# Moving POOL's tensor products to DVE, and two row scalings from DVE to ACT, in a recurrent block with a mixture of experts

## The edit

Five kinds of products move from POOL to DVE as new functions: the input gate times v, its product with beta, the gating of the mixture, the product with the recurrent output and the final sum. Two row scalings, of the normalised rows (`scale_x`) and of the first expert's rows (`weigh_first`), move from DVE to ACT. In DVE's period the convolutions of chunks 0 and 1 stand at the end of the period before and that of chunk 2 ahead of the low halves of v; ACT's high halves of v stand earlier too. POOL keeps the reciprocal root, the index copy and the gathers.

```diff
--- before.py
+++ after.py
@@ -978,6 +978,7 @@
         sg_ready, gh_hi_ready, n2_ready = sem("sg_ready"), sem("gh_hi_ready"), sem("n2_ready")
         x2_hi_ready, gelu2_done, gv_hi_ready = sem("x2_hi_ready"), sem("gelu2_done"), sem("gv_hi_ready")
 
+        ya_weighed = sem("ya_weighed")
         xr_ready, x_lo_ready, conv_done, v_lo_ready = sem("xr_ready"), sem("x_lo_ready_3"), sem("conv_done"), sem("v_lo_ready")
         om_ready, scan_done, gh_ready, gh_lo_ready = sem("om_ready"), sem("scan_done"), sem("gh_ready"), sem("gh_lo_ready")
         moe_ready, mlp_added, hawk_added, x2r_ready = sem("moe_ready"), sem("mlp_added"), sem("hawk_added"), sem("x2r_ready")
@@ -1230,6 +1231,22 @@
                         ins = act.activation(xT_hi[:, k], T_ps[:, k], ACT.Copy, scale=t["gamma1"][:, k:k + 1])
                     ins.then_inc(x_hi_ready, 1)
 
+            def scale_x(b):
+                if real(b):
+                    act.wait_ge(xn_in, 16 * (b + 1))
+                    room(act, x2_turned, b - 2)
+                    room(act, x_turned, b)
+                    for q in range(GROUP):
+                        ins = act.activation(scaled[:, q], xn_t[:, q], ACT.Copy, scale=t["r1"][:, ds(GROUP * b + q, 1)])
+                    ins.then_inc(xr_ready, 1)
+
+            def weigh_first(b):
+                if real(b):
+                    act.wait_ge(y_in[0], 16 * GROUP * (b + 1))
+                    for q in range(GROUP):
+                        ins = act.activation(ya[:, q], ya[:, q], ACT.Copy, scale=t["wts"][:, 0, ds(GROUP * b + q, 1)])
+                    ins.then_inc(ya_weighed, 1)
+
             def copy_v(b, chunks=range(KV)):
                 for c in chunks if real(b) else ():
                     act.wait_ge(in_done, 2 * KV * b + c + 1)
@@ -1327,19 +1344,23 @@
                 if real(p):
                     gelu_gate(p, par)
                 high_v(p, 0)
+                high_v(p, 1)
                 gelu(b, 0)
-                high_v(p, 1)
+                high_v(p, 2)
                 gelu(b, 1)
                 high_gv(b, 0)
                 if draining(p):
                     high_gh(p - 1)
-                high_v(p, 2)
                 gelu(b, 2)
                 high_gv(b, 1)
                 gelu(b, 3)
                 high_gv(b, 2)
                 high_gv(b, 3)
-                gates(p, range(0, KV))
+                gates(p, [0])
+                scale_x(p + 1)
+                gates(p, [1])
+                weigh_first(b)
+                gates(p, [2])
                 if not draining(p):
                     high_gh(p - 1)
                 high_x(p + 1)
@@ -1359,6 +1380,7 @@
                 gelu_gate(0, 0)
                 for c in range(KV):
                     high_v(0, c)
+                scale_x(1)
                 prepare(range(GATES, GATES + 2))
                 gates(0, [0])
                 high_x(1)
@@ -1373,6 +1395,7 @@
                 root(0)
 
             prepare(range(0, IN))
+            scale_x(0)
             high_x(0)
             prepare(range(IN, IN + 2))
             act.wait_ge(const_ready, 1)
@@ -1416,16 +1439,6 @@
                 ch.link(dve.scalar_tensor_tensor(poly[:], poly[:], 2.0, z[:], ALU.mult, ALU.add))
                 dve.tensor_scalar(t["log_rate"][:], poly[:], ALPHA_LOG_SCALE, None, ALU.mult).then_inc(rate_ready, 1)
 
-            def scale_x(b):
-                if real(b):
-                    dve.wait_ge(xn_in, 16 * (b + 1))
-                    room(dve, x2_turned, b - 2)
-                    room(dve, x_turned, b)
-                    for q in range(GROUP):
-                        ins = dve.tensor_scalar(scaled[:, q], xn_t[:, q], t["r1"][:, ds(GROUP * b + q, 1)],
-                                                None, ALU.mult)
-                    ins.then_inc(xr_ready, 1)
-
             def low(b, gamma, hi, lo, hi_ready, lo_ready, used, value):
 
                 dve.wait_ge(hi_ready, b + 1)
@@ -1457,11 +1470,8 @@
                     ins.then_inc(conv_done, 1)
 
             def mixture(b):
-                for n in range(2):
-                    dve.wait_ge(y_in[n], 16 * GROUP * (b + 1))
-                for q in range(GROUP):
-                    ins = dve.tensor_scalar(ya[:, q], ya[:, q], t["wts"][:, 0, ds(GROUP * b + q, 1)], None, ALU.mult)
-                ch.link(ins)
+                dve.wait_ge(ya_weighed, b + 1)
+                dve.wait_ge(y_in[1], 16 * GROUP * (b + 1))
                 for q in range(GROUP):
                     ins = dve.scalar_tensor_tensor(ya[:, q], yb[:, q], t["wts"][:, 1, ds(GROUP * b + q, 1)], ya[:, q],
                                                    ALU.mult, ALU.add)
@@ -1488,6 +1498,33 @@
                     dve.wait_ge(hawk_done, 2 * b + n + 1)
                     xs = x2[:, par, 2 * n:2 * n + 2].rearrange("p q d -> p (q d)")
                     dve.tensor_tensor(xs, O_ps[:, n], xs, ALU.add).then_inc(hawk_added, 1)
+
+            def admit(b):
+
+                for c in range(KV):
+                    dve.wait_ge(xg1_ready, KV * b + c + 1)
+                    dve.wait_ge(beta_ready, KV * b + c + 1)
+                    dve.tensor_tensor(inj[:, c], inj[:, c], beta_h[:, c], ALU.mult).then_inc(xg_ready, 1)
+
+            def input_gate(b):
+                if real(b):
+                    for c in range(KV):
+                        dve.wait_ge(sig_done, 2 * KV * b + KV + c + 1)
+                        dve.tensor_tensor(inj[:, c], inj[:, c], vc[:, c], ALU.mult).then_inc(xg1_ready, 1)
+
+            def gate_mixture(b):
+                if real(b):
+                    dve.wait_ge(sg_ready, b + 1)
+                    dve.tensor_tensor(mix[:], mix[:], ya[:], ALU.mult).then_inc(gated, 1)
+
+            def finish_out(b, par):
+                if real(b):
+                    dve.wait_ge(gated, b + 1)
+                    dve.wait_ge(mlp_added, 2 * b + 2)
+                    dve.tensor_tensor(mix[:], mix[:], x2[:, par], ALU.mult).then_inc(out_mult, 1)
+                    dve.wait_ge(out_mult, b + 1)
+                    dve.wait_ge(x_in, 16 * (b + 1))
+                    dve.tensor_tensor(mix[:], mix[:], x_t[:], ALU.add).then_inc(out_done, 1)
 
             def recur(b, par):
                 for c in range(KV):
@@ -1536,46 +1573,50 @@
                 convolve(0, 0, 2)
                 low_v(0, 1)
                 low_v(0, 2)
-                scale_x(1)
                 prepare(range(GATES, GATES + 2))
                 low_x(1)
                 prepare(range(GATES + 2, GATES + 4))
                 rates()
                 prepare(range(GATES + 4, BATCHES))
+                input_gate(0)
                 one_minus(0)
                 convolve(1, 1, 0)
+                convolve(1, 1, 1)
 
             def period(p, par):
                 b = p - 2
-                convolve(p, par, 1)
                 if real(b):
                     low(b, t["gamma2"], x2T_hi, x2T_lo, x2_hi_ready, x2_lo_ready, grow_done, 2 * KG * b)
                 if real(p - 3):
                     add_mlp(p - 3, 1 - par)
+                convolve(p, par, 2)
                 low_v(p, 0)
-                convolve(p, par, 2)
+                low_v(p, 1)
                 multiply(b, 0)
-                low_v(p, 1)
+                low_v(p, 2)
+                if real(p - 1):
+                    admit(p - 1)
                 multiply(b, 1)
                 low_gv(b, 0)
                 if draining(p):
                     recur(p - 1, 1 - par)
                     low_gh(p - 1)
-                low_v(p, 2)
                 multiply(b, 2)
                 low_gv(b, 1)
                 multiply(b, 3)
+                finish_out(p - 3, 1 - par)
                 low_gv(b, 2)
                 low_gv(b, 3)
-                scale_x(p + 1)
                 if real(p - 1) and not draining(p):
                     recur(p - 1, 1 - par)
                     low_gh(p - 1)
                 if real(b):
                     mixture(b)
                 low_x(p + 1)
+                input_gate(p)
                 if real(p - 1):
                     add_hawk(p - 1, 1 - par)
+                gate_mixture(b)
                 one_minus(p)
                 convolve(p + 1, 1 - par, 0)
                 if real(p - 1):
@@ -1584,9 +1625,9 @@
                         ins = dve.tensor_scalar(scaled[:, q], x2[:, 1 - par, q], r2[:, q:q + 1], float(D) ** 0.5,
                                                 ALU.mult, ALU.mult)
                     ins.then_inc(x2r_ready, 1)
+                convolve(p + 1, 1 - par, 1)
 
             prepare(range(0, IN))
-            scale_x(0)
             low_x(0)
             prepare(range(IN, IN + 2))
             convolve(0, 0, 0)
@@ -1597,26 +1638,6 @@
         def _(pool):
             def period(p, par):
                 b = p - 1
-                if real(b):
-                    for c in range(KV):
-                        pool.wait_ge(xg1_ready, KV * b + c + 1)
-                        pool.wait_ge(beta_ready, KV * b + c + 1)
```

(16 more changed lines are left out.)

## The computation

```python
xn = _layernorm(x)                                   # x: (8, 1024, 256)
# recurrent part, s = _L0_attn_ref(xn, ...)
xr = _rmsnorm(xn, gamma1)
gate, v = split(einsum('btd,hd->bth', xr, W_in))     # 2 x 384
v = causal_depthwise_conv(v, conv_w, conv_b)         # 4 taps
forget, inp = split(einsum('bth,gh->btg', v, W_gates) + b_gates)
alpha = exp(-8 * softplus(forget_base) * sigmoid(forget))
beta = sqrt(1 - alpha**2 + 1e-6)
xg = beta * sigmoid(inp) * v
h = linear_scan(alpha, xg)
x2 = xn + (gelu(gate) * h) @ W_out.T
gate2, v2 = split(_rmsnorm(x2, gamma2) @ W_grow.T)   # 2 x 512
s = x2 + (gelu(gate2) * v2) @ W_shrink.T
# mixture of experts: each row goes to 2 of 8 experts
g = silu(w_a * y[row, expert_a] + w_b * y[row, expert_b])
out = x + s * g
```

## Baseline

| what | value |
|---|---|
| time, median of 3 runs (lowest to highest) | 1556.41 us (1552.39 to 1564.81) |
| span of the profiled execution | 1556.5 us |
| busy share of the span: PE, DVE, ACT, POOL | 85%, 74%, 51%, 41% |
| one period, from a scan to the next (DVE, 1160.88 to 1211.41 us) | 50.5 us |
| busy in 1138 to 1188 us: PE, DVE, ACT, POOL | 46.18, 44.48, 31.61, 26.17 us |
| granted PE clock in the same stretch, share of full speed | 0.97 |
| mean of four stretches of 50 us from 1088 us on: PE, DVE, ACT, POOL | 45.09, 43.71, 30.45 (sum 121.80), 24.90 us |
| L1474, DVE, low half of v, 1000 to 1400 us | 24 times, mean 1770 ns |
| L1454, DVE, copy of 128x3, 1000 to 1400 us | 12 times, mean 1816 ns |
| L1425 and L1463, DVE, row scalings, 1000 to 1400 us | 32 times each, mean 348 and 381 ns |

### Its profile

How to read it: one execution, slowest core, us unless ns; L and a number is a source line. 1 busy time by engine, 2 the same in 40 slices (tenths; PEclk the granted TensorE clock), 3 DMA queues, 4 the chain that set the end, 5 groups by cost and what they waited for, 6 DMA issues and landing times. The chain is left out here.

```text
span 1556.5 us, 27608 instructions
## 1 busy us (share of the span) xinstructions
PE 1316.6 (85%) x7519; PEld 1103.8 (71%) x7521; DVE 1157.4 (74%) x2252; ACT 801.4 (51%) x1592; POOL 632.8 (41%) x761
## 2 busy tenths in 40 slices
PE   5733599999999999977789988899898998889966
PEld 2311388888888888865567877788677877778755
DVE  7879756566566566555688889888888889888863
ACT  3445444444444444434666665666466755666542
POOL 1260433333333333200236435554446445553545
PEclk9865599999999999998899999999999999999978
DMA  7840152222222222210112112212221112211222
GB/s 255 258 135 1 37 167 85 71 74 72 71 73 74 71 72 73 58 52 27 41 41 62 48 55 82 73 37 68 67 81 49 52 61 81 67 41 46 63 67 68
DMA packets 95093, 115.79 MB, mean 74 GB/s; under 512 B 10808, under 2 KB 84288, under 8 KB 95040
## 3 DMA queue, kind: packets, MB, share of 16 engines
q1 hardware_dynamic: 82368, 80.52, 16.1%
q0 software_dynamic: 12672, 34.62, 7.6%
HBM read 80.50 MB, written 34.60 MB: 74 GB/s over the span
## 5 line engine op out<-in xcount | busy, mean ns | idle before, releaser
L778 ACT ACTIVATE h_hi<-hT_ps 128x256 fp32r<-128x256 f32 x272 | 89.6, 381 | 226.7 <-PE hT_ps L714 226.7
L1616 POOL TENSOR_TENSOR inj<-inj,vc 128x512 f32<-128x512 f32 x48 | 66.9, 1410 | 324.6 <-ACT inj L1280 323.9
L819 DVE TENSOR_TENSOR h_lo<-hT_ps,h_hi 128x256 fp32r<-128x256 f32 x272 | 102.8, 420 | 110.2 <-ACT h_hi L778 110.2
L1062 PE MATMUL A_ps<-x2T_hi,wa_hi 128*128 128x512 f32 x256 | 110.6, 432 | 56.8 <-DVE shared L1517 51.2
L727 PE MATMUL y_ps<-w_hi,h_hi 128*128 x544 | 154.8, 285 | 1.6 <-DVE h_lo L819 1.4
L812 DVE TENSOR_TENSOR h<-h_ps,relu 128x512 f32<-128x512 f32 x136 | 94.1, 692 | 80.4 <-ACT relu L771 80.4
L729 PE MATMUL y_ps<-w_hi,h_lo 128*128 x544 | 153.7, 283 | 0.0
L728 PE MATMUL y_ps<-w_lo,h_hi 128*128 x544 | 153.7, 282 | 0.0
L1633 POOL DMA_INDIRECT shared<-y_rows,yidx x128 | 134.9, 1054 | 37.9 <-issue 37.6
L656 POOL DMA_INDIRECT xg<-xn_rows,idx x136 | 135.1, 994 | 22.1 <-issue 20.9
L1062 PE MATMUL A_ps<-v_hi,wa_hi 128*128 128x512 f32 x288 | 121.3, 421 | 21.3 <-DVE v_lo L1474 21.2
(11 more groups left out here) (209 smaller groups left out, 3955.6 us busy)
## 6 DMA issues: line engine op xcount, KB each, us to landing
y_rows<-y_sb SPq DMA_DIRECT2D x136, 128.0 KB, 1.7
shared<-in_L_attn_x SPq DMA_DIRECT2D x32, 512.0 KB, 4.6
shared<-in_L_ffn_w SPq DMA_DIRECT2D x16, 512.0 KB, 6.5
xn_rows<-shared SPq DMA_DIRECT2D x16, 512.0 KB, 5.1
xn_t<-xn_rows SPq DMA_DIRECT2D x16, 512.0 KB, 3.8
shared<-xn_rows SPq DMA_DIRECT2D x16, 512.0 KB, 3.9
out<-shared SPq DMA_DIRECT2D x16, 512.0 KB, 3.2
xg<-xn_rows,idx POOLq DMA_INDIRECT x136, 2.8
```

What stands on the lines that cost most here:

```text
L819: dve.tensor_tensor(h_lo[:, n % 2, half], hT_ps[:, part, 0:H // 2], h_hi[:, n % 2, half].bitcast(F32), ALU.subtract).then_inc(h_lo_ready, 1)
L1062: pe.matmul(out, lhs_hi, rhs_hi, start=first, stop=False)
```

## Timing with the edit

Run time went down by 6.6%.

The changed kernel takes 1458.63 us (median of 4 runs, 1456.38 to 1465.1) against 1554.74 us before (4 runs, 1552.39 to 1564.81): a ratio of 0.9339, with a 95% interval from 0.9303 to 0.9375, 96 us less. The profiled execution has a span of 1454.3 us.

What follows compares the result with a forecast made beforehand. TensorE was to bound the recurrent part: 45 us busy plus about 1 us of waits, 46 us a period, saving 4.5 us in each of some 15 periods, 67 us, to 1488 us, between 1462 and 1520.

Steps and rivals of the forecast that it cites:

- The main cause: In the recurrent part, POOL's tensor products hold up DVE, so TensorE waits about 4 us a period for gated MLP products.
- TensorE's busy time as the floor of the period: In the recurrent part TensorE's work, about 45 of every 50 us, stays and bounds the period after the change.
- The waits that remain: About 1 us a period of TensorE waits stays, as DVE's results for the output projection come hardly earlier.
- DVE's load: DVE's work a period in the recurrent part: 44.1 - 8.5 + 7.4 - 2.3 = 40.7 us, less than TensorE's 45.
- The time for which DVE was held: DVE held up by POOL each period: 5.7 us in the copy and L1474, about 2.8 in the mixture.
- The slower outcome: If DVE's long rows were not POOL's doing: DVE carries 49 us, period 52 us, 1580 us in all; chance 0.04.

## Afterwards

### Why the prediction missed its range

**The main cause is as forecast.** The prediction said that POOL's tensor products hold up DVE's operations, that TensorE waits for DVE, and that without these products TensorE bounds the period. Moving these products alone, with the old order and the scalings on DVE, takes the recurrent part from 866.2 to 774.8 us, of 772.6 with the whole change. The counterpart shows that it is POOL's work and not its results: with nine idle products a period added on POOL, on data that nobody needs (the low half of the last weight is left out to make room, the number of matmuls stays), the changed kernel goes from 1458.6 to 1584.5 us, and DVE's busy time in two periods from 77.5 to 97.3 us at the same instructions.

The Trainium skill, in "SBUF — State Buffer", section "SBUF: two separate sides", describes the pair of SBUF ports that DVE and GpSimd share as an exclusive lock that blocks the other side completely, and counts DVE operations with two SBUF inputs among those that take it against a GpSimd operation that reads SBUF. The traces agree: with the products back on POOL, a low half with both inputs in SBUF took 2.27 us where 0.68 is usual, while DVE's product just ahead of it, with one input in PSUM, ran at 0.68 us inside the same POOL operation of 2.65 us. The copy of 128x3, with one input, was held too, 6.09 us in the kernel before where 0.17 is usual, so two inputs are not the only case. That this port is the thing contended for was not isolated further here.

**The step that failed: TensorE's busy time as the floor of the period.** The prediction took TensorE's 45 busy us in 50 as work that stays, added 1 us of waits, and came to 46 us a period and 1488 us. Part of this busy time was itself a consequence of the waits. After 4.84 us of idle time in the trace before, the granted clock is 0.50 of full speed, the lower of the clock's two levels (1.2 and 2.4 GHz), and matmuls start 0.43 us apart instead of 0.23; seven steps take 3.16 us where they take 1.6 at the short step. With the waits gone the granted clock is 1.00 instead of 0.93 to 0.97, and TensorE's busy time in two periods falls from 91.2 to 86.6 us. That is 2.3 us a period that the sum didn't have: its term of 45 us measures 43.3.

**The waits that remain were put too high,** at 1 us a period, for the output projection, whose inputs from DVE were said to come hardly earlier. Measured over ten periods TensorE idles 0.47 us a period (437.47 us less 432.77 busy), and all of it in the three pairs of periods in which DVE has the 3 us gap told at the end; no wait for inputs of the output projection is listed, before or after.

**The sum by what was measured.** In the two-period stretches the idle time of TensorE falls from 4.8 to 0.5 us a period and its busy time by 2.3, 6.6 in all. From the first scan to the fifteenth, over fourteen periods and with the first ones, a period goes from 50.2 to 44.0 us, which gives 87 us; the drain at the end gives 5.7 and the start 0.8, together the 93.6 us of the recurrent part. Forecast were 4.5 us in each of fifteen periods, 67 us; measured are 96 us in the medians, and 1458.6 us lies 3.4 us under the range's lower end of 1462. These last 3.4 us are less than the start of the recurrent part differs between profiles (681.7 to 691.6 us), so whether the time falls just outside the range or just inside is chance. That a period saves some 6 us and not 4.5 is not.

**DVE's load came out 2 us under the sum.** Forecast were 40.7 us a period, measured are 38.7. The time for which DVE was held had been put at 8.5 us a period; with the products alone moved, DVE goes from 44.1 to 40.8 us a period while the products add 7.4, so about 10.7 had been held. It changes nothing in the end, since TensorE is the limit, as was said. With the scalings put back on DVE the load is 40.8 us and the time 1460.4 us, so moving them was of no use to the end result.

**The order was passed over in the forecast.** With products still on POOL the new order of DVE and ACT is worth 17.6 us of the recurrent part by itself, and with the scalings moved as well 49.0 us (866.2 - 817.2). In these traces POOL's burst then falls behind DVE's first gated product in every full period and not in every second one, and, with the scalings moved, three of the mixture's four sums get ahead of the other burst. With the products moved and the scalings on DVE, the order's share is 6.9 us (774.8 - 767.9). The parts of the change do not add up: two of them lessen a harm that the third removes.

**The slower outcome,** 1580 us in case DVE's long rows were not POOL's doing, is ruled out by the run with idle products: DVE's rows lengthen though no engine needs what POOL makes.

### What to carry to other kernels

An operation that a row shows as long and busy may be held up: compare it with the same form elsewhere in the trace, and look at what POOL does from its start to its end. When a wait of TensorE is to be removed, look at the pitch of the matmuls behind it; if they run at the lower clock level, that time comes back as well, and today's busy share is no floor. Where several changes cure the same wait, try the one that removes its source alone before crediting the others.

### What the runs showed of the hardware

A DVE operation can be held for more than one POOL operation. With the products back on POOL a low half of v took 6.40 us, over four POOL products that follow each other without a gap, and got in where the next product, which waited for the one before, began 0.16 us later. It is not always so: in the kernel before, the mixture's four sums (4.55 us from 1169.48 us on) took 1.28, 1.52, 1.51 and 0.47 us, and each of the first three ended 0.3 us after one of three POOL products that also follow each other without a gap. What decides it stays open.

In the changed kernel DVE stands idle about 3.0 us, with no releaser that the profile shows, at the start of three turns of its loop:

```profile
1128.32 1.41 DVE L1447 SCALAR_TENSOR_TENSOR x2T_lo<-T_ps,gamma_sb,x2T_hi 128x512 fp32r<-128x512 f32 x2 [3.00 <-issue]
```

Two periods with that gap take 88.4 to 88.7 us, and 86.0 us without it. The changed kernel and the two with idle products, which show the same gap, have 43 or 44 packets on one of the instruction queues; in the other five profiled kernels the gap at that place is at most 0.44 us and the packets are 26 or 27. The Trainium skill, in "Runtime: NRT & Kernel Launch", section "Instruction fetch mechanics", says that a taken branch to a target outside the fetched window makes the sequencer fetch it first. The extra packets agree with that; no run here tested it. It may be why the kernel with products and order but without the scalings on ACT has the shortest recurrent part, 767.9 us.
